# A low-rank adapted linear layer and a routed side network: W sums on VectorE, and a second phase spread over steps

### Which function is being tuned?

```python
# 1. base layer with an adapter chosen for each of the 8 batches (rank 16)
h = x @ W.T + bias + (x @ A[ids].T) @ B[ids].T          # W is 2048 x 2048
# 2. side network on h
q      = h @ Wq.T                                       # 64 wide
scores = (q @ Wr.T) @ (keys @ Wr.T).T / sqrt(48) + log_rel   # 512 slots
idx    = top_k(scores, 8)
w      = softmax(q . keys[idx] / sqrt(64) + log_rel[idx])
aux    = (w @ values[idx]) @ Wvd.T @ Wvu.T              # through 128 wide, back to 2048
var    = log1p(var(h));  norm = var / (mean(var) + 1e-6)     # the mean runs over all tokens
learned= gelu(h @ Wu1.T + bu1) @ Wu2.T + bu2            # 512 wide
u      = clip(norm * 0.5 + sigmoid(learned) * 2.5, 0, 5)
gate   = sigmoid(gate_w1 * clip((u - 0.5) / 1.5, 0, 1) + gate_bias);  gate[gate < 0.05] = 0
out    = x + h + gate * aux
```

### What does the change do?

Six things change together.

1. The sums of W (T1, T2, T4, T3 and T1 again) are made by VectorE in place of GpSimd, at tiles given in tables. M1's W11 is loaded straight into the resident region `t_res`, split from there, and then overwritten by T1 and later T2.
2. T2 stays in `t_res` through the whole first phase; it isn't stored, and M6 of later pairs doesn't load it. The setup of the side network's tables, which uses that region, moves from the second pair to the last.
3. The first pair's x11 is loaded into `v_t` and stays there for S3; before, it was loaded twice.
4. Second phase: the split of h runs two steps ahead with four buffers; selection, masking, softmax, normalising and transposing of a tile lie in steps of their own; VectorE's addition stands behind the split of h, one step after its auxiliary pass, which itself stands last in TensorE's step.
5. The loop has 128 steps. Steps 0 to 31 form x + h of the last two batches and store it to `r_dram`; steps 32 to 127 do the auxiliary passes of batches 0 to 5.
6. After the loop stands a written-out sequence: the last batch's chain over all four token tiles, with the 16 auxiliary passes of batch 6 between (ScalarE empties the bank, GpSimd adds), then those of batch 7 (VectorE adds), with x + h loaded again from `r_dram`.

```diff
-        T1_AT, T2_AT, T4_AT, T3_AT, T1B_AT = -1, HT, 2 * HT, 3 * HT - 3, 5 * HT - 4
+        T1_AT = dict(zip((1, 2, 3, 4, 5, 6, 9, 11), range(HT)))
+        T2_AT = dict(zip((8, 10, 12, 13, 14, 15, 16, 17), range(HT)))
+        T4_AT = {18 + o: o for o in range(HT)}
+        T3_AT = {M7 * HT - 3 + o: o for o in range(HT)}
+        T1B_AT = {M5 * HT - 3 + o: o for o in range(HT)}
...
-        VALUES_AT = {PAIR + M6 * HT + i: i for i in range(KT)}
-        ROWS = NB + 2
+        VALUES_AT = {LAST + M7 * HT + i: i for i in range(KT)}
         STEPS = NB * KT
-        SCORE_AT = {1: 0, 4: 1, 7: 2, 10: 3}
-        TURN_AT = {3: 0, 6: 1, 9: 2, 12: 3}
-        Z_AT = {7: 0, 13: 1}
-        AUX_LAG = 2 * KT - 1
-        NAUX = NB * KT
+        SCORE_AT = {2: 0, 5: 1, 8: 2, 11: 3}
+        MASK_AT = {3: 0, 6: 1, 9: 2, 12: 3}
+        NORM_AT = {4: 0, 7: 1, 10: 2, 13: 3}
+        TURN_AT = {5: 0, 8: 1, 11: 2, 14: 3}
+        Z_AT = {9: 0, 15: 1}
+        NPRE = 2 * KT
+        NAUX = STEPS - NPRE
...
+            def load_x11(k):
+                sp.dma_start(v_t[:, k, :], x[0, k]).then_inc(v_in[k], 16)
+            def load_r(n):
+                if n < NPRE:
+                    b, o = NB - 2 + n // KT, n % KT
+                else:
+                    b, o = (n - NPRE) // KT, n % KT
...
+                sp.dma_start(r_x[:, n % 4, :], x[b, o]).then_inc(rxh_in[n % 4], 16)
...
+                sp.dma_start(r_h[:, n % 4, :], h_dram[b, o]).then_inc(rxh_in[n % 4], 16)
+            def load_last(k):
+                sp.wait_ge(h_used, (NB - 1) * KT + k + 1)
...
+                sp.dma_start(r67[k][:], r_dram[k]).then_inc(r67_in[k], 16)
...
+            for step in range(STEPS):
+                if step + 4 < STEPS:
+                    load_h(step + 4)
+                if step + 2 < STEPS:
+                    load_r(step + 2)
+                if step >= (NB - 1) * KT + 3:
+                    load_last(step - (NB - 1) * KT - 3)
...
@@ VectorE @@
+            def make_t1(o):
+                wait_w(dve, "t1", o)
+                dve.wait_ge(wl_ready, o + 1)
+                dve.tensor_tensor(t_res[:, o, :], w_raw("t1", o), t_res[:, o, :], SUB).then_inc(t_ready, 1)
...
+                if g in T1_AT:
+                    make_t1(T1_AT[g])
...
@@ VectorE, second phase @@
+            for step in range(STEPS):
...
+                if step + 2 < STEPS:
+                    h_lo(step + 2)
+                a = aux_of(step - 1)
+                if a is not None:
+                    add_out(a)
...
                     if k in SCORE_AT:
                         selected(b * TT + SCORE_AT[k])
-                        masked(b * TT + SCORE_AT[k])
-                    if k - 1 in SCORE_AT:
-                        normalise(b * TT + SCORE_AT[k - 1])
+                    if k in MASK_AT:
+                        masked(b * TT + MASK_AT[k])
+                    if k == 3:
+                        gate(b)
+                    if k in NORM_AT:
+                        normalise(b * TT + NORM_AT[k])
...
-                a = aux_of(step)
-                if a is not None:
-                    add_out(a)
...
+            for o in range(KT):
+                add_last(o)
@@ TensorE, second phase @@
-            for step in range(ROWS * KT):
+            for step in range(STEPS):
                 c, k = step // KT, step % KT
-                a = aux_of(step)
-                if a is not None:
-                    aux_pass(a)
...
+                u_pass(step)
+                if k == 1:
+                    query_pass(step - 1)
+                if k > 0:
                     query_pass(step)
-                if 1 <= c <= NB and k in SCORE_AT:
+                if c >= 1 and k in SCORE_AT:
                     attention_pass(b * TT + SCORE_AT[k])
+                a = aux_of(step)
+                if a is not None:
+                    aux_pass(a)
```

More of the change, by code:

```diff
@@ L189, in bass_adaln_ffn @@
         hraw = at(at_v, "hraw", [P, 4, S])
-        h_sp = at(at_v + 8 * K, "h_sp", [P, 2, 2, S], f32r)
+        h_sp = [at(where, f"h_sp{i}", [P, 2, S], f32r)
+                for i, where in enumerate((at_v + 8 * K, at_v + 12 * K, at_lora, at_lora + 4 * K))]
+        r67 = [at(where, f"r67_{k}", [P, 2, S]) for k, where in enumerate(wu_at)]
         wt_sp = at(at_xop + 16 * K, "wt_sp", [P, 2, TT, 2, P], f32r)
@@ L223, in bass_adaln_ffn @@
         t_out = [sem(f"t_out{i}") for i in range(NWR)]
-        t2_out = sem("t2_out")
+        v_in = [sem(f"v_in{i}") for i in range(HT)]
         s1_ready = sem("s1_ready")
@@ L270, in bass_adaln_ffn @@
         hr_in = [sem(f"hr_in{i}") for i in range(4)]
-        rx_in = [sem(f"rx_in{i}") for i in range(4)]
-        rh_in = [sem(f"rh_in{i}") for i in range(4)]
+        rxh_in = [sem(f"rxh_in{i}") for i in range(4)]
         hh_ready = sem("hh_ready")
@@ L304, in bass_adaln_ffn @@
         out_ready = sem("out_ready")
-        out_in = [sem(f"out_in{i}") for i in range(4)]
-        TOPK_STEPS = 5
+        step_out = [sem(f"step_out{i}") for i in range(4)]
+        r67_in = [sem(f"r67_in{i}") for i in range(KT)]
+        ev_ready = sem("ev_ready")
+        last6_ready = sem("last6_ready")
+        last7_ready = sem("last7_ready")
+        last_out = sem("last_out")
+        SEL_STEPS = 3
+        MSK_STEPS = 2
         GATE_STEPS = 8
@@ L544, in load_t, with load_h @@
             def load_t(o):
-                sp.dma_start(t_res[:, o, :], w[HT + o, :, 0:WT]).then_inc(tb_in[o], 16)
+                sp.dma_start(t_res[:, o, :], w[o, :, 0:WT]).then_inc(tb_in[o], 16)
+            def load_x11(k):
+                sp.dma_start(v_t[:, k, :], x[0, k]).then_inc(v_in[k], 16)
+            def load_h(m):
+                c, k = m // KT, m % KT
+                if m == 0:
+                    sp.wait_ge(v_ready, HT * NPAIR)
+                    sp.wait_ge(h_ready, h_index(NPAIR - 1, M5, HT - 1) + 1)
+                wait(sp, hl_ready, m - 3)
+                if k == 0 and c % 2 == 0:
+                    stored(c // 2)
+                sp.dma_start(hraw[:, m % 4, :], h_dram[c, k]).then_inc(hr_in[m % 4], 16)
@@ new lines, in stored @@
+            def stored(p):
+                done = 4 * HT * (p + 1)
+                for i in range(NST):
+                    sp.wait_ge(h_out[i], 16 * ((done - i + NST - 1) // NST))
+            def load_r(n):
[3 more added lines that the diff above has]
+                    b, o = (n - NPRE) // KT, n % KT
+                if n == 0:
+                    sp.wait_ge(main_done, TILES)
+                    sp.wait_ge(wl_ready, TILES)
+                    stored(NPAIR - 1)
+                wait(sp, r_ready, n - 3)
+                sp.dma_start(r_x[:, n % 4, :], x[b, o]).then_inc(rxh_in[n % 4], 16)
+                if 4 <= n < NPRE + 4:
+                    sp.wait_ge(step_out[n % 4], 16 * (n // 4))
+                elif n >= NPRE + 4:
+                    sp.wait_ge(out_ready, n - 4 - NPRE + 1)
+                sp.dma_start(r_h[:, n % 4, :], h_dram[b, o]).then_inc(rxh_in[n % 4], 16)
@@ L552, in _ @@
+            load_x11(1)
+            load_x11(2)
             sp.wait_ge(ids_in, 16)
             load_a(0)
[L554 to L557, removed]
+            for k in range(3, HT):
+                load_x11(k)
+            load_t(1)
             sp.dma_start(bias_sb[:], base_bias).then_inc(small_in, 16)
@@ L606, in _ @@
                     load_a(p + 1)
-                if g == PAIR + M2 * HT + 4:
+                if q == M3 and o == 2 and p == NPAIR - 1:
+                    for m in range(4):
+                        load_h(m)
+                if g == LAST + M6 * HT + 7:
+                    sp.wait_ge(wl_ready, LAST + M7 * HT)
                     sp.dma_start(wvd_sb[:], wvd_t).then_inc(wvd_in, 16)
@@ L623, in _ @@
                 nw += 1
[L625 to L648, removed]
-            for step in range(ROWS * KT):
-                if step + 3 < STEPS:
-                    load_h(step + 3)
-                a = aux_of(step + 3)
-                if a is not None:
-                    load_r(a)
+            load_r(0)
+            load_r(1)
+            for step in range(STEPS):
[5 more added lines that the diff above has]
+                    load_last(step - (NB - 1) * KT - 3)
+            for k in range(KT - 3, KT):
+                load_last(k)
+            for o in range(KT):
+                sp.wait_ge(last6_ready, o + 1)
+                sp.dma_start(out[NB - 2, o], r67[o][:, 0, :]).then_inc(last_out, 16)
+            for o in range(KT):
+                sp.wait_ge(last7_ready, o + 1)
+                sp.dma_start(out[NB - 1, o], r67[o][:, 1, :]).then_inc(last_out, 16)
             for i in range(4):
-                sp.wait_ge(out_in[i], 16 * NAUX // 4)
+                sp.wait_ge(step_out[i], 16 * STEPS // 4)
+            sp.wait_ge(last_out, 16 * 2 * KT)
         @block.gpsimd
@@ L823, in split_x_hi @@
                     act.wait_ge(s3_ready, HT * p + k + 1)
+                    src = v_t[:, k, :]
```

(173 more changed lines are left out.)

479 lines of the change are left out of this document (249 added, 230 removed).

### What does the profiler show before the change?

How to read it: one execution, slowest core, us unless ns; L and a number is a source line. 1 busy time by engine, 2 the same in 40 slices (tenths; PEclk the granted TensorE clock), 3 DMA queues, 4 the chain that set the end, 5 groups by cost and what they waited for, 6 DMA issues and landing times. The chain is left out here.

```text
span 2232.6 us, 24897 instructions
## 1 busy us (share of the span) xinstructions
PE 2027.0 (91%) x8682; PEld 1623.7 (73%) x8682; DVE 1247.6 (56%) x1632; ACT 686.6 (31%) x1035; POOL 478.1 (21%) x307
## 2 busy tenths in 40 slices
PE   7788979999999999999999999998888888888945
PEld 6566857887777888888888888786776776777733
DVE  3484558644368736458736458634555545555443
ACT  3322323332235333234333234432222213212210
POOL 4564234110021211012201012000222222222224
PEclk9889989999999999999999999999999999998956
DMA  6676558555466745356745356622555554555547
GB/s 219 232 254 234 197 182 264 179 184 171 159 202 200 235 130 189 124 197 219 236 129 185 131 196 219 211 71 76 174 190 183 188 190 168 188 191 171 194 132 268
DMA packets 194050, 416.57 MB, mean 187 GB/s; under 512 B 26564, under 2 KB 27588, under 8 KB 193798
## 3 DMA queue, kind: packets, MB, share of 16 engines
q1 hardware_dynamic: 147846, 322.68, 44.9%
q10 hardware_dynamic: 46080, 92.30, 10.9%
HBM read 322.61 MB, written 92.27 MB: 186 GB/s over the span
## 5 line engine op out<-in xcount | busy, mean ns | idle before, releaser
L1481 PE MATMUL bank<-xop,wsp 128*128 128x512 f32 x1792 | 716.6, 400 | 52.8 <-DVE xop L1063 38.5
L1482 PE MATMUL bank<-xop,wsp 128*128 128x512 f32 x1792 | 706.8, 394 | 0.0
L1483 PE MATMUL bank<-xop,wsp 128*128 128x512 f32 x1792 | 705.2, 394 | 0.0
L1481 PEld LDWEIGHTS bank<-xop,wsp 128*128 128x128 f32 x1792 | 341.3, 190 | 142.0 <-DVE xop L1063 43.6
L1482 PEld LDWEIGHTS bank<-xop,wsp 128*128 128x128 f32 x1792 | 341.5, 191 | 75.0 <-issue 3.8
L1483 PEld LDWEIGHTS bank<-xop,wsp 128*128 128x128 f32 x1792 | 341.1, 190 | 73.7
L1063 DVE TENSOR_TENSOR wsp<-wraw,wsp 128x1024 fp32r<-128x1024 f32 x216 | 288.1, 1334 | 166.0 <-ACT wsp L771 165.7
L771 ACT ACTIVATE wsp<-wraw 128x1024 fp32r<-128x1024 f32 x216 | 227.9, 1055 | 304.8 <-PE bank L1483 266.4
L765 POOL TENSOR_TENSOR r_h<-r_h,r_x 128x512 f32<-128x512 f32 x128 | 167.0, 1305 | 620.5 <-DMA r_h<-h_dram 620.5
L1519 PE MATMUL bank<-h_sp,wu 128*128 128x512 f32 x512 | 215.6, 421 | 13.6 <-DVE h_sp L1063 13.6
L1145 DVE TENSOR_TENSOR sums<-sums,stage 128x1024 f32<-128x1024 f32 x116 | 164.0, 1414 | 93.5 <-ACT stage L857 93.5
(11 more groups left out here) (154 smaller groups left out, 2073.5 us busy)
## 6 DMA issues: line engine op xcount, KB each, us to landing
xraw<-in_x SPq DMA_DIRECT2D x264, 256.0 KB, 4.2
wraw<-in_w SPq DMA_DIRECT2D x131, 512.0 KB, 3.8
wraw<-t_dram SPq DMA_DIRECT2D x104, 512.0 KB, 3.5
h_dram<-stage ACTq DMA_DIRECT2D x128, 256.0 KB, 4.0
hraw<-h_dram SPq DMA_DIRECT2D x128, 256.0 KB, 3.7
r_x<-in_x SPq DMA_DIRECT2D x128, 256.0 KB, 4.1
r_h<-h_dram SPq DMA_DIRECT2D x128, 256.0 KB, 3.4
out<-o_st ACTq DMA_DIRECT2D x128, 256.0 KB, 3.5
```

Of the source, the lines that this page charges most:

```text
L1481: pe.matmul(ps, wsp[:, slot, 0, f], x_hi(i), start=(k == 0), stop=False)
L1482: pe.matmul(ps, wsp[:, slot, 0, f], x_lo(i), start=False, stop=False)
L1483: last = pe.matmul(ps, wsp[:, slot, 1, f], x_hi(i), start=False, stop=(k == HT - 1))
```

### How fast was the old version?

| | |
|---|---|
| median of 3 runs | 2245.46 us |
| the profiled execution's own time | 2234.41 us |
| its span in the trace | 2232.6 us |
| mean granted TensorE clock | 0.947 |
| TensorE, matmuls (PE) | 2027.0 us, 91% |
| VectorE (DVE) | 1247.6 us, 56% |
| ScalarE (ACT) | 686.6 us, 31% |
| GpSimd (POOL) | 478.1 us, 21% |
| moved by DMA | 416.57 MB, 187 GB/s |

### What was predicted before the run?

The prediction took TensorE to bound the kernel; first pair 35, second phase 105 and tail 60 us sum to 200 us off 2245, giving 2045 us, 8 times in 10 between 1995 and 2110.

### Did it help?

The edit saved 11.0% of the run time.

The kernel after takes 1996.02 us (median of 4, 1991.19 to 1998.36) against 2241.77 us before (median of 4): ratio 0.890, 95% interval 0.887 to 0.893. The profiled execution took 1995.2 us, its span is 1993.4 us.

A forecast was written before the change was run, and what follows sets the result against it.

The forecast's parts named there:

- TensorE is the bound, and only its idle time and its low clock can be bought back: Whole kernel: TensorE busy without a gap in 860 to 1300 us; only idle or lower-clock stretches can be bought back.
- The addition behind selection and masking holds TensorE: Second phase, steps 31 to 127: TensorE waits 65.1 us for o_st; the addition moves from last to near VectorE's front.
- A step of 4.6 us, 105 us: Second phase, steps 31 to 127: steps fall from 5.7 to 4.6 us, so 96 steps save about 105 us.
- the allowance of 0.2 us: Second phase: matmuls count to 4.4 us a step; the forecast took 4.6.
- Transfers of 1 to 1.5 MB a step, the feared way to slower: Second phase: loads saturate transfers and every step waits; with first-pair and tail losses, near 2260 us; slower by over 0.5%: 0.02.
- The first pair of batches, where the W sums are made, 35 us: First 430 us: half of TensorE's 62.7 us idle time returns, with the clock it cost: 35 us.
- W sums at 1.23 us each on VectorE: First pair: 40 sums at about 1.23 us add 49 us of work to VectorE, 60% busy there, and free GpSimd.
- The tail behind the last matmul with Wu1, 60 us: From 2119 us to the end at 2232 us: 113 us shrink to 50 to 55 us when pipelined, 60 us less.

### Why was the forecast right, and where its sizes were off?

The forecast of 2045 us named three gains, 35 + 105 + 60 = 200 us. They are 61 + 125 + 53 = 239 us in the traces, and the kernel takes 1996 us, 1 us inside the range of 1995 to 2110 us; one of its four executions, 1991.2 us, lies outside. Two of the three terms were 20 us and more too small and one too large, so the forecast held by the width of its range and not by its sizes. The main cause of the gain is the order of VectorE's list in the second phase: with only two moves in the kernel before (masking one step later, the addition ahead of selection) it takes 2117.6 us instead of 2238.3, and 99 of the 125 us gained in that phase's loop (up to the last matmul with Wu1) are there. The other way round, with masking and the addition put back, the kernel after takes 2169.2 us, 173 us more. The rest is 61 us of the first phase and 53 us of the tail, which have causes of their own.

- **TensorE is the bound, and only its idle time and its low clock can be bought back: right.** The loop behind the first auxiliary pass runs 422 us after without a gap at a clock of 1.00; before, it was idle 72 us of 549 and had a clock of 0.93, which cost some 46 us more. The Trainium skill, "TensorE: Matmul & The Clock Gate", section "HAM oscillation — how this bites in real kernels", says that an engine kept waiting between bursts falls back to half rate and starts the next burst cold. The trace before agrees: behind a wait of 2.25 us for the addition the matmuls start every 0.43 us for 2.7 us, and every 0.23 us again after that.
- **The addition behind selection and masking holds TensorE: right, but it named one half.** The forecast gave the gain to the addition's new place near the front of VectorE's step, and did not name masking's move. Moving only the addition in the kernel before turned the 65 us of waits for its result into 38 us of waits for the split of h, and 39 us left the loop; moving only masking left 19 us of waits for the addition and took 67 us off the stretch behind the first auxiliary pass (77 us off the whole loop). Masking can't start before attention at the end of TensorE's step, so whatever stands behind it is late, addition or split. Put back into the kernel after, the addition alone costs 48 us, masking alone 57 us, both 173 us. With both put back the loop is 45 us longer than in the kernel before, so the loop's other changes (the split of h two steps ahead, four buffers for it, the auxiliary pass at the end of TensorE's step) are worth something with the new order only; why they cost without it stays open. Each puts a wait of its own into VectorE's list. With masking put back VectorE waits 37 to 38 us for attention, whether or not the addition is put back too. With the addition put back there is a ring: ScalarE issues that addition's store before it copies the next h, and VectorE's next split waits for the copy, 110 to 113 us in all instead of 33, whether or not masking is put back too. In the kernel after VectorE has slack in the same stretch, 64 us in which its addition waits for TensorE; that leaves room for part of either wait, and with both put back one stands behind the other. The waits are shown by the traces; that this is why the two cost 68 us more together than alone is argued.
- **A step of 4.6 us, 105 us: mis-sized.** It is 4.44 us, the 4.4 that the count of matmuls gave; the allowance of 0.2 us was not needed, and 118 us are gained behind the first auxiliary pass. The first auxiliary pass before starts at 1570.5 us and not at 1563, so the steps took 5.65 us instead of the 5.7 of the forecast, and those ahead of it 4.02 us instead of 3.8. The latter gained some 6 us in all instead of nothing. 26.5 us of the loop's 125 are not in the two moves; a wait of 12 us for the query's bank, which remains with the two moves and is gone in the kernel after, is the part that a trace names. The rest was not separated.
- **Transfers of 1 to 1.5 MB a step, the feared way to slower: did not happen.** In 1400 to 1446 us, some 12 of the first steps, the transfers ran at 324 to 328 GB/s with the engines' share at 0.90 to 0.95, and TensorE had no gap. The last steps, with the extra loads of x + h, reached 295 GB/s on average without a wait.
- **The first pair of batches, where the W sums are made, 35 us: the step that failed, in size.** The forecast was half of 62.7 us of idle time, 31 us, and with it the lower clock, for which 4 us remain. Over the whole first phase 45 us of idle time went (38 of them in the first 430 us) and 16 us of lower clock: 61 us. The sums on VectorE bring 32 of them (with them on GpSimd again the kernel takes 2029.1 us and the second phase starts 31.9 us later). The other 29 us come with the rest of the change there: W11 as the resident tile, x11 loaded once, T2 neither stored nor loaded, the new tables. Among these no run decides, and how the two parts would add up in the other order was not run. With the sums on GpSimd, TensorE's wait for split x is 7.6 us instead of 38.5 before, so that wait was cured by this part and not by the engine, which I had named first.
- **W sums at 1.23 us each on VectorE: right for 30 of the 40.** The other ten took 2.30 to 2.32 us, among them five of the eight of the first T1; together they took 11 us more than the forecast had for them. Each of the ten started while GpSimd had a sum of x running, and none of the 30 did. The Trainium skill, "SBUF — State Buffer", section "SBUF: two separate sides", calls the port pair that the two engines share an exclusive lock, which goes for a whole instruction to the one that starts first, while the other blocks; on VectorE it counts instructions with two inputs in SBUF, as these have. The trace agrees that the order of the starts decides: two sums that VectorE started 0.08 and 0.30 us ahead of GpSimd's took 1.22 us, and GpSimd's took 2.29 and 2.07 us instead of 1.30. It differs in that the one ahead was not always untouched: a sum of GpSimd that was 0.88 us ahead took 2.12 us (GpSimd's spans are rough in the profile).
- **The tail behind the last matmul with Wu1, 60 us: 53 us.** It went from 113.7 to 60.7 us. The written-out sequence brings it, as forecast: in the kernel after with masking and the addition put back in the loop the tail still takes 61.2 us. About half could be had without it: moving only the addition in the kernel before shortens its tail to 86.7 us, and with masking's move as well to 91.4 us. It ended at 60.7 us and not at 50 to 55.

### What carries over to other kernels?

In a pipeline of engines that each run one list in order, look for an instruction that can start only at the end of the bound engine's step, and put nothing that the next step needs behind it: give it the next step, and put the short releases first. Count also the stores that an engine issues between its computations, as they wait like any other instruction and hold what comes behind. When such waits repeat, the clock that they cost belongs in the sum, here two fifths of the gain in the loop (46 of 118 us). And test two moves that act on the same wait alone and together, since their effects don't add up: put in, they took 77 and 39 us off the loop alone and 99 together; put back, they cost 48 and 57 us alone and 173 together.

### What did the runs show of the hardware?

- Waits of 0.6 to 3 us in the mean, one every few steps, keep the mean granted clock below full speed for a whole phase: 0.93 with TensorE idle 13% of the stretch in the kernel before, 0.90 with 19% (kernel after, masking and addition put back), 0.97 with 6% (kernel before, masking moved), 0.99 with 3% (both moved), 1.00 without a gap.
- One core moved 328 GB/s by DMA (reads and writes) at a busy share of 0.95, while a matmul of 512 columns still started every 0.22 us:

```profile
1400.00:1415.00 15.00, 15.00 (x64) 12.30 (x63) 8.62 (x12) 6.46 (x9) 5.47 (x4) 0.94 0.90 324
1415.00:1446.00 31.00, 31.00 (x140) 25.68 (x139) 8.86 (x14) 7.49 (x11) 12.71 (x10) 1.00 0.95 328
```

- One subtraction of 128x1024 fp32 tiles takes GpSimd 2.4 to 3.4 us and VectorE 1.22 us, or 2.3 us where it starts while GpSimd is at a sum of x (128x512, 1.30 us by itself). The order of the starts shows in these two pairs of the kernel after:

```profile
78.83 2.12 POOL L738 TENSOR_TENSOR xraw<-xraw,v_t 128x512 f32<-128x512 f32 x1 [4.65 <-DMA xraw<-in_x]
79.71 2.31 DVE L1168 TENSOR_TENSOR t_res<-wraw,t_res 128x1024 f32<-128x1024 f32 x1
...
277.97 1.22 DVE L1185 TENSOR_TENSOR wraw<-wraw,t_res 128x1024 f32<-128x1024 f32 x1
278.05 2.29 POOL L750 TENSOR_TENSOR xraw<-xraw 128x512 f32<-128x512 f32 x1 [7.44 <-DMA xraw<-s_dram]
```
